# An opening reordered around whole-precision weight products, and an edge stage that builds its one-hots first

**Trace summary.** The page is one execution under the profiler, slowest core; times in us unless marked ns, Lnnn a source line. Parts: engine busy times, 40 slices in busy tenths (PEclk is TensorE's granted clock), DMA queues, the critical chain, the costliest instruction groups (busy, mean ns, idle before and its releaser), DMA issues.

```text
span 1673.7 us, 19704 instructions
## 1 busy us (share of the span) xinstructions
PE 1495.9 (89%) x7225; PEld 1195.6 (71%) x7225; DVE 887.3 (53%) x1635; ACT 536.6 (32%) x1097; POOL 313.4 (19%) x213
## 2 busy tenths in 40 slices
PE   2789997899999597798999998898799999999997
PEld 2677775678778475578888876676577677788885
DVE  5632445786524422867441356589666733256654
ACT  2322224571101022643213412447344462411110
POOL 4000002001100021524021240030411024034223
PEclk9999999999999699899999999998899999899998
DMA  5000364001003633210210112100000003011101
GB/s 162 28 18 0 102 207 160 1 26 63 27 6 137 231 121 119 88 63 21 73 44 26 37 64 73 32 26 1 1 1 20 7 1 112 1 38 50 38 25 62
DMA packets 53232, 96.80 MB, mean 58 GB/s; under 512 B 5461, under 2 KB 13705, under 8 KB 52880
## 3 DMA queue, kind: packets, MB, share of 16 engines
q1 hardware_dynamic: 49536, 88.47, 16.3%
q0 software_dynamic: 3600, 7.03, 1.6%
HBM read 69.37 MB, written 26.11 MB: 57 GB/s over the span
## 4 chain that ended last, share of the span: by engine, by line
PE 69%; DVE 16%; DMA 6%; issue 4%; ACT 4%; POOL 0%; SPq 0%; DVEq 0%; ACTq 0%; POOLq 0%
PE PS L2467 14%; PE PS L2468 14%; PE PS L2469 14%; PE PS L3087 5%; PE PS L2728 3%; PE PS L2729 3%; PE PS L2887 2%; PE PS L2665 2%; PE PS L2904 2%; DVE chmax L2356 2%; PE PS L2742 2%; PE PS L2743 2%; DMA x_mix<-xq 1%; PE PS L3066 1%; DMA x_t<-in_x_dram 1%
## 5 line engine op out<-in xcount | busy, mean ns | idle before, releaser
L3087 PE MATMUL PS<-P,VX 125*128 125x250 f32 (+3 forms) x352 | 125.2, 438 | 0.0
L2356 DVE TENSOR_REDUCE chmax<-PS 125x1 f32<-125x500 f32 (+2 forms) x144 | 76.0, 547 | 56.9 <-PE PS L3020 28.8
L1609 ACT ACTIVATE P<-PS 125x250 f32<-125x250 f32 (+3 forms) x176 | 73.7, 431 | 95.1 <-PE PS L3076 55.3
L3020 PE MATMUL PS<-KA,QA 128*125 128x500 f32 (+2 forms) x144 | 74.6, 549 | 10.2 <-DVE chmax L2356 4.8
L2742 PE MATMUL PS<-y_hi,AT 125*125 125x512 f32 x200 | 81.5, 407 | 2.4 <-DVE y_lo L2284 2.4
L1388 ACT ACTIVATE hE_was<-PS,cols 128x500 f32<-128x500 f32 (+1 forms) x48 | 29.3, 610 | 160.0 <-PE PS L2469 160.0
L2743 PE MATMUL PS<-y_lo,AT 125*125 125x512 f32 x200 | 80.6, 403 | 0.0
L3066 PE MATMUL PS<-QA,KA 128*125 128x250 f32 (+1 forms) x176 | 77.5, 440 | 2.0 <-ACT P L1609 2.0
L946 POOL TENSOR_TENSOR WA_hi<-WA_was,zero 128x2048 fp32r<-128x2048 f32 x6 | 21.7, 3624 | 303.9 <-PE PS L2665 106.8
L2030 DVE SCALAR_TENSOR_TENSOR acc<-PS,gate,acc 125x512 f32<-125x512 f32 x70 | 52.6, 751 | 41.9 <-PE PS L2469 41.8
L1181 ACT ACTIVATE LNS<-LNS 125x1 f32<-125x1 f32 x50 | 10.2, 203 | 189.7 <-DVE LNS L1649 189.6
(11 more groups left out here) (513 smaller groups left out, 4317.2 us busy)
## 6 DMA issues: line engine op xcount, KB each, us to landing
mW_was<-in_L_ffn_W_dram SPq DMA_DIRECT2D x16, 512.0 KB, 3.9
x_t<-in_x_dram SPq DMA_DIRECT2D x20, 250.0 KB
y_slots<-ysl SPq DMA_DIRECT2D x17, 256.0 KB, 2.0
W2all<-in_L_ffn_W_dram SPq DMA_DIRECT2D x8, 512.0 KB
W1all<-in_L_ffn_W_dram SPq DMA_DIRECT2D x8, 512.0 KB
x_mixed<-x_t SPq DMA_DIRECT2D x10, 250.0 KB
x_rows<-xnS SPq DMA_DIRECT2D x10, 250.0 KB
x_two<-X SPq DMA_DIRECT2D x10, 250.0 KB
```

The lines of the kernel that those rows point to most:

```text
L1609: drain(act.activation(P[g % NP][:, off:w], bank(key)[0:TILE, off:w], ACT.Exp), key)
L2356: ins = dve.tensor_reduce(chmax[:, a, i, q:q + 1], bank(key)[0:TILE, 0:piece_width(i, q)], AX_X, ALU.max)
L3020: ins = pe.matmul(o[:, 0:even_w], QA[:, h, blk(i, TILE)], KA[:, h, 500 * q:500 * q + even_w], start=True, stop=not diagonal)
L3087: ins = pe.matmul(o[:, off:w], VX[:, b, j, DH * a:DH * a + 2 * DH], P[g % NP][:, off:w], start=(j == 0), stop=(j == last_key(c)))
```

**Timings so far.**

| what | value |
|---|---|
| median of 3 runs | 1679.03 us (1677.6 to 1679.29) |
| profiled execution | 1675.44 us, span 1673.7 us |
| TensorE / VectorE / ScalarE / GpSimd busy in the span | 1495.9 / 887.3 / 536.6 / 313.4 us |
| TensorE busy from 20 to 30, 30 to 40, 60 to 70 us | 2.80, 2.80, 2.27 us |
| TensorE busy from 288 to 386 us | 88.71 of 98 us |
| DMA rate from 0 to 10 us, 10 to 20 us | 151, 244 GB/s |
| opening, one VectorE statistics (L1647) | 690 ns |
| opening, one transposition of the last weight (L2509, 128 columns) | 272 ns |
| x tile waits of VectorE in the opening (L1647 after DMA) | 18.3 us in 6 |

**Task.**

```python
# x: (1250, 512) f32; src, dst: 21250 edge ends, sorted by dst
xn = _layernorm(x, axis=-1)
x = x + gnn0(xn, edges, ...) + mix0(xn, Wq, Wk, Wv, W1, W2)
x = x + ffn0(_layernorm(x)); ...           # a second layer of the same three parts follows

def mix0(x, Wq, Wk, Wv, W1, W2):
    q, k, v = x @ Wq.T, x @ Wk.T, x @ Wv.T
    q = softmax(q, axis=-1) * dim ** -0.5
    k = softmax(k, axis=-2)
    context = einsum('bnd,bne->bde', k, v)
    x = einsum('bnd,bde->bne', q, context) + x
    return x @ W1.T @ W2.T + x
```

**Modification.** W2, in its first place in the load queue, is transposed before any row tile; W2T is kept whole (one copy). MI is now made from whole float32 W1 and W2T, with the identity added by one more matmul into the same bank, and G from whole Wv and MI. So GpSimd's splits of W1 and Wv are gone. Each row tile gets one block of MI and one of Wk's transposition (tiles 0 to 3), or one of G and one of Wq's (tiles 4 to 7); the vectors come last. Four x tiles are in flight, the normalised tile is written straight to its lasting place, and its low part is made later, between the maxima of the first key block. In the edge stage ScalarE builds its first two one-hot sets before it clears its part of AT and waits for the stores, and VectorE takes the low parts of the products beside one set later.

```diff
-        WORK = [("wt", w, ib) for w in ("k", "2") for ib in range(FB)] + [("vec",)]
-        WORK += [("mi", b) for b in range(FB)] + [("g", b) for b in range(FB)]
-        WORK += [("wt", "q", ib) for ib in range(FB)]
+        FIRST_WORK = [("wt", "2", ib) for ib in range(FB)]
+        WORK = [[("mi", b), ("wt", "k", b)] for b in range(FB)] + [[("g", b), ("wt", "q", b)] for b in range(FB)]
+        WORK += [[]] * (NT - len(WORK) - 1) + [[("vec",)]]
 # loads
-            load_x(("x", 0), xin, 0)
-            load_x(("x", 1), xin, 1)
+            sp.dma_start(raw2[:], natural(L0_mix_W2)).then_inc(raw2_in, 16)
+            load_first(0)
+            load_first(1)
+            sp.dma_start(W1p.lo32[:], natural(L0_mix_W1)).then_inc(unit_in[0], 16)
             sp.dma_start(rawk[:], natural(L0_mix_Wk)).then_inc(rawk_in, 16)
+            load_first(2)
+            load_first(3)
...
+            for i in range(WIDE, NT):
+                sp.wait_ge(ln_xnf, i - WIDE + 1)
+                load_first(i)
+                if i == WIDE:
+                    sp.dma_start(Wvr[:], natural(L0_mix_Wv)).then_inc(unit_in[1], 16)
+                elif i == WIDE + 1:
                     sp.dma_start(rawq[:], natural(L0_mix_Wq)).then_inc(rawq_in, 16)
+            load_vectors()
 # GpSimd
-            split("W1")
-            split("Wv")
 # ScalarE
+                    if w == "2":
+                        completed(act, key)
+                        drain(act.activation(W2T.lo32[:, ib, :], bank(key), ACT.Copy), key)
...
+                    act.activation(MIf[:, b, :], bank(key), ACT.Copy).then_inc(mi_whole, 1)
+                    hi(key, MI.hi[:, b, :], bank(key))
 # VectorE
-                    if i >= 2:
-                        completed(dve, ("xt", 0, i - 2))
-                        dve.wait_ge(ln_lo, i - 1)
-                    ln_norm(0, i, xt_[i % 2][:], xnf[i % 2][:])
-                    dve.wait_ge(ln_hi, i + 1)
-                    dve.tensor_tensor(xn.lo[:, i, :], xnf[i % 2][:], xn.hi32[:, i, :], ALU.subtract)\
-                        .then_inc(ln_lo, 1)
+                    ln_norm(0, i, x4_[i % WIDE][:], xn.lo32[:, i, :])
...
+            k_maxs(0, rows_low)          # rows_low(4 tiles) ahead of each of the three maxima
 # TensorE, block b of MI
-                    product(key, opened(key), [(of(W1p, al, jb, blk(key[1])), of(W2T, al, jb, al)) for jb in range(FB)])
+                    for jb in range(FB):
+                        ins = pe.matmul(o, W1p.lo32[:, jb, blk(key[1])], W2T.lo32[:, jb, :], start=(jb == 0),
+                                        stop=(jb == FB - 1), skip_group_check=True)
+                        if jb == 0:
+                            pe.matmul(o[:, blk(key[1])], ident[:], ident[:], start=False, stop=False,
+                                      skip_group_check=True)
 # TensorE, block of G
-                    product(key, opened(key), [(of(Wvp, al, eb, blk(key[1])), of(MI, al, eb, al)) for eb in range(FB)])
+                    for eb in range(FB):
+                        ins = pe.matmul(o, Wvr[:, eb, blk(key[1])], MIf[:, eb, :], start=(eb == 0),
+                                        stop=(eb == FB - 1))
 # edge stage, ScalarE: set_still(0) and set_still(1) now stand ahead of these
             act.activation(AT[:, 0:4, :], zero[...] ...).then_inc(at_zero, 1)
             act.wait_ge(wt_out[0], 16 * 3)
             act.wait_ge(wt_out[1], 16 * 3)
             carried(act, ("mo", NT - 1))
             for i in (NT - 2, NT - 1):
                 x_stored(act, ("xmix", i))
 # edge stage, VectorE
-                    for key in BESIDE[:2] if g == 0 else beside_after(g - 1) if g <= SETS else []:
+                    for key in BESIDE[:2] if g == 1 else beside_after(g - 2) if g >= 2 else []:
```

More of the change, by code:

```diff
@@ L105, in build @@
         xnT = Pair("xnT", [128, FB, N], S[2], SLOT)
-        rawk = at("rawk", [128, FB, D], F32, S[4])
+        rawk = at("rawk", [128, FB, D], F32, S[4] + 16384)
         raw2 = at("raw2", [128, FB, D], F32, S[4] + 8192)
@@ L112, in build @@
         T0 = S[4] + 32768
-        xt_ = [at(f"x_t{r}", [125, D], F32, T0 + 2048 * r) for r in range(2)]
-        xnf = [at(f"xnf{r}", [125, D], F32, T0 + 4096 + 2048 * r) for r in range(2)]
+        x4_ = [at(f"x_t{r}", [125, D], F32, T0 + 2048 * r) for r in range(WIDE)]
+        xt_ = x4_[0:2]
+        MIf = at("MIf", [128, FB, D], F32, A0)
+        Wvr = at("Wvr", [128, FB, D], F32, A0 + 16384)
         bl2B = at("bl2B", [125, D], F32, T0 + 4096)
@@ L321, in build @@
         ln_lo = sem("ln_lo")
-        mi_sum, mi_hi, mi_ready = sem("mi_sum"), sem("mi_hi"), sem("mi_ready")
+        mi_whole = sem("mi_whole")
         k_max = sem("k_max")
@@ L385, in plan_ring @@
                 ring_at[0] += 1
-        WORK = [("wt", w, ib) for w in ("k", "2") for ib in range(FB)] + [("vec",)]
-        WORK += [("mi", b) for b in range(FB)] + [("g", b) for b in range(FB)]
-        WORK += [("wt", "q", ib) for ib in range(FB)]
+        FIRST_WORK = [("wt", "2", ib) for ib in range(FB)]
+        WORK = [[("mi", b), ("wt", "k", b)] for b in range(FB)] + [[("g", b), ("wt", "q", b)] for b in range(FB)]
+        WORK += [[]] * (NT - len(WORK) - 1) + [[("vec",)]]
         def work_after(i):
-            return WORK[2 * i:2 * i + 2] if i < NT - 1 else WORK[2 * i:]
+            return WORK[i]
+        plan_ring(FIRST_WORK)
         for i in range(NT):
@@ L465, in build @@
         UNITS += [("aWv", 1), ("aWq", 0), ("aWk", 1)]
-        WIDE_STAGES = ["xn", "xm0", "xa3", "xm1"]
+        WIDE_STAGES = ["x", "xn", "xm0", "xa3", "xm1"]
         X_LOADS = ["x", "xmix", "xr2", "xq", "xa3", "xm1"]
@@ L658, in build @@
             landed[region] += 16
-            unit_no[name] = (region, landed[region], sum(u != "Wqk1" for u in unit_no) + 1)
+            unit_no[name] = (region, landed[region], sum(u not in ("W1", "Wv", "Wqk1") for u in unit_no) + 1)
         def unit_pair(name):
@@ L681, in load_x, with load_first @@
                 sp.dma_start(xt_[r][:], view[i]).then_inc(x_in[r], 16)
-            load_x(("x", 0), xin, 0)
-            load_x(("x", 1), xin, 1)
+            def load_first(i):
+                r, n = x_no[("x", i)]
+                sp.dma_start(x4_[r][:], xin[i]).then_inc(x_in[r], 16)
+            sp.dma_start(raw2[:], natural(L0_mix_W2)).then_inc(raw2_in, 16)
+            load_first(0)
+            load_first(1)
+            sp.dma_start(W1p.lo32[:], natural(L0_mix_W1)).then_inc(unit_in[0], 16)
             sp.dma_start(rawk[:], natural(L0_mix_Wk)).then_inc(rawk_in, 16)
+            load_first(2)
+            load_first(3)
             def load_vectors():
@@ L754, in _ @@
             completed(sp, ("xt", 0, NT - 1))
-            sp.wait_ge(ln_lo, NT)
+            sp.wait_ge(ln_xnf, NT)
             sp.dma_start(bl2B[:], row(L0_gnn_bl2)).then_inc(row_in, 16)
@@ L1191, in work_hi @@
                     _, w, ib = key
-                    hi(key, {"k": WA, "2": W2T, "q": WB}[w].hi[:, ib, :], bank(key))
+                    if w == "2":
+                        completed(act, key)
+                        drain(act.activation(W2T.lo32[:, ib, :], bank(key), ACT.Copy), key)
+                    else:
+                        hi(key, {"k": WA, "q": WB}[w].hi[:, ib, :], bank(key))
                 elif key[0] == "mi":
                     b = key[1]
-                    act.wait_ge(mi_sum, b + 1)
-                    act.activation(MI.hi[:, b, :], MI.lo32[:, b, :], ACT.Copy).then_inc(mi_hi, 1)
+                    completed(act, key)
+                    act.activation(MIf[:, b, :], bank(key), ACT.Copy).then_inc(mi_whole, 1)
+                    hi(key, MI.hi[:, b, :], bank(key))
                 elif key[0] == "g":
                     hi(key, G.hi[:, key[1], :], bank(key))
+            for key in FIRST_WORK:
+                work_hi(key)
             ln_sqrt(0, 0)
@@ L1206, in _ @@
                     act.wait_ge(ln_xnf, i + 1)
-                    act.activation(xn.hi[:, i, :], xnf[i % 2][:], ACT.Copy).then_inc(ln_hi, 1)
+                    act.activation(xn.hi[:, i, :], xn.lo32[:, i, :], ACT.Copy).then_inc(ln_hi, 1)
                 if i >= 1:
@@ L1276, in _ @@
             completed(act, ("mo", NT - 1))
[L1277 to L1283, removed]
             act.wait_ge(edge_ready, 1)
             fit = act.value_load(flags[0:1, 20:21], min_val=0, max_val=1)
[L1287 to L1300, removed]
             def set_still(g):
@@ L1332, in _ @@
             set_still(1)
+            act.activation(AT[:, 0:4, :], zero[0:TILE, 0:1].broadcast_to((TILE, 4 * N))
+                           .rearrange("p (j n) -> p j n", j=4), ACT.Copy).then_inc(at_zero, 1)
+            act.wait_ge(wt_out[0], 16 * 3)
+            act.wait_ge(wt_out[1], 16 * 3)
+            carried(act, ("mo", NT - 1))
+            for i in (NT - 2, NT - 1):
+                x_stored(act, ("xmix", i))
+            with act.If(fit == 0):
+                with act.Fori(0, NT) as w:
```

(61 more changed lines are left out.)

**Predicted.** The prediction took the opening to be bound by latencies, not by TensorE. Its terms, opening 25 us less, first maxima 1 us more, edge stage 5 us less, summed as 1679 - 25 + 1 - 5 = 1650 us, range 1642 to 1661.

**Effect.** New time over old: 0.9838, so faster.

The changed kernel took 1653.86 us (median of 4 runs, 1652.61 to 1658.91) against 1679.16 us before (median of 4): a ratio of 0.9838, 95% interval 0.981 to 0.9866, 25.3 us less. The profiled execution has a span of 1650.9 us (before 1673.7).

The account below looks back on a forecast made before the run.

Parts of the forecast that it names:

- the end of the opening: Opening, up to the first key block: shorter chains start that block near 61 us instead of 86, 25 us less.
- the tile: Opening: each of eight row tiles costs about 4.6 us, 37 us together; VectorE needs about 4 us per tile.
- the start: Opening: tiles can start at about 17 us, when W2, two x tiles and W1 have landed.
- a whole-float32 matmul of 512 columns at 0.88 us: MI and G blocks: estimated from 438 ns for 250 columns; four matmuls make a block, 3.5 us.
- 1 us given back at the first maxima: First key block: the low rows moved there cost about 1 us of the opening's gain.
- the stages between are unchanged: Between the opening and the edge stage: no change, with no term in the sum.
- 5 us from the edge stage: Edge stage: TensorE waits 9.3 us for `move` and 1.7 us for `still`; 5 us of this expected back.
- The strongest case to the other side: Opening: float32 matmuls at slow clock throughout, 8.5 us a tile, no edge gain, 1685 us; slower by over 0.2%: chance 0.03.

**Why the kernel became faster, and which steps of the prediction held.**

**The main cause has two halves of about equal size.** The opening reaches the first key block at 64.3 us instead of 86.05, since its chain no longer waits 7.60 us for an x tile and 7.73 us for MI's last low part, made at 67.7 us, which stood behind a row tile on VectorE. GpSimd's split of W1 is gone too; with it put back, the first MI matmul waits 8.1 us for it. Each part put back brings a wait back, as told below. The edge stage runs from its first to its last one-hot matmul in 86.7 us instead of 96.2, since TensorE waits 2.2 us for `move` and not 9.3. With the edge stage alone put back as before, the kernel took 1666.64 us. That is 12.8 us more than the changed kernel, the edge stage's part. It is 13.7 us less than the 1680.32 us of the kernel before timed beside it: what the opening is worth at the end. Each of the two is known to some 5 us.

**No single part of the opening made its gain.** With two x tiles in flight the kernel took 1665.54 us, with MI and G made from pairs split by GpSimd 1663.02 us, with the old order of work and loads 1663.61 us, against 1653.86 us. The key block then started at 73.4, 72.0 and 73.9 us. The three losses, 9.1, 7.7 and 9.6 us, add up to 26.4 us, more than the 21.75 us that all of them together brought: they are links of chains that run side by side, and each hides part of the others. With the low rows back in the loop the key block came 4.2 us later, at 68.5, but the time didn't differ (1654.73 us).

**Step: the end of the opening, forecast 61 us and 25 us gained; measured 64.3 and 21.75.** The direction and the mechanism held, and two terms were mis-sized. The first is the tile. I took TensorE as its bound and gave 4.6 us for each of eight, without a sum for it. A tile with a block of MI took 5.09 us and one with a block of G 4.71, together 39.2 us and not 37. Both are one loop through VectorE (statistics, normalising, low parts) and ScalarE (copies of 0.48 to 0.63 us, four of them in the chain of an MI tile, two in that of a G tile). I had summed VectorE's work alone, 4 us, and found it below TensorE's. But VectorE waits for ScalarE within each tile, since the low parts need the high ones, so the two add. Moving the low rows back into the loop showed it: TensorE's work was the same, every tile took 5.31 us, and the key block came 4.2 us later. TensorE was not far behind as a bound, though. It was busy for 4.74 of the 5.09 us and for all of the 4.71, so little could have been gained from VectorE and ScalarE alone. The second term is the start. The first MI matmul ran from 15.29 us, earlier than the 17 forecast, but the third x tile landed at 20.93 us, and until then only one tile's work could be done. The second tile had been there since 12.6 us; its normalising stands behind the third tile's statistics in VectorE's program. TensorE lost little by it (it idled 0.69 us before that tile), as it was still at the first MI block, at a granted clock of 0.67.

**Step: a whole-float32 matmul of 512 columns at 0.88 us.** Held: the four matmuls of a G block take 3.60 us (the trace shows them as eight records), so 0.90 us each, where a one-pass matmul takes 0.24 us. The Trainium skill, "FP8 and Floating Point Precision", section "TensorE Precision Notes", counts four passes through the array for true FP32; the trace comes near that, at 3.75 times.

**Step: 1 us given back at the first maxima.** Held for the low rows: from the key block to the first transposition took 12.6 us with them and 11.6 us without. It took 9.9 us before, though. The other 1.7 us are a cost that I had not foreseen: the granted clock was 0.85 there against 1.00, and the first matmuls took 0.42 us each, as at 1.2 GHz, and not 0.23. Before them TensorE had idled for 3.05 and then 2.24 us at the end of the opening.

**Step: the stages between are unchanged.** Their work is; their length in the profile is not, by 3.5 us. From the first key transposition to the last store of the mixing stage the same 834 matmuls took 185.4 us instead of 181.9, at a granted clock of 0.97 instead of 1.00. In five of the six kernels with one thing put back the stretch took 186.2 to 188.7 us at 0.97 or 0.96; in the sixth, with the low rows back in the loop, it took 181.8 us at 1.00. So the length follows the clock. In the changed kernel it fell to 1.2 GHz three times, behind waits of TensorE of 1.91, 3.10 and 2.38 us. The Trainium skill, "TensorE: Matmul & The Clock Gate", section "What's actually happening", says that the gate is set by how busy the array has been; the trace agrees as far as the falls all follow waits. But the wait alone doesn't decide it: the kernel before waits 1.91, 3.10 and 2.33 us at the same matmuls, and its clock stayed at 2.4 GHz. Nor is it shown that the change made the clock fall. Each profile is one execution, and 13 executions of the kernel before alone ranged from 1674.57 us at a mean clock of 0.960 to 1687.0 us at 0.951. Whether these 3.5 us belong to the changed kernel or to the execution that was profiled stays open.

**Step: 5 us from the edge stage.** The mechanism was right and the size was too small by more than half. I took half of the waits for `move` and `still`, 11.0 us in all. The stage lost 9.5 us between its first and last one-hot matmul and 2.5 us ahead of it (7.5 us after the last store, not 10.0, at a granted clock of 1.00 and not 0.83, so that part of the 2.5 may be the clock's). That makes 12 us in the trace, and 12.8 by the run with it put back. The larger part is VectorE's order: with its low parts back one set earlier, and nothing else, the kernel took 1663.87 us, and the one-hot stage 94.0 us instead of 86.7. VectorE had stood behind a high part that ScalarE made only after its own one-hots: it waited for such parts 17.2 us in all before the change, 2.9 after it and 13.7 with the order put back. The `move` tiles of the next set, which needed nothing from ScalarE, stood behind that, and TensorE's wait for them went 9.3, 2.2 and 8.6 us.

**The sum.** Forecast 1650 us, measured 1653.86: inside the range of 1642 to 1661, but partly by luck, as errors cancel: 3 us too much for the opening's gain and, in the profile, 5 us of clock and 4 us at the end of the span not foreseen, against 7 us too little for the edge stage. The strongest case to the other side, float32 matmuls at the slow clock throughout and 1685 us, did not come about. Of the float32 blocks only the first one of MI ran slow (0.67 granted from 10 to 20 us); from 20 to 60 us the clock was 0.99 to 1.00, with TensorE busy for 7.6 to 10.0 us of each ten.

**What to carry to other kernels.**

When two engines pass each tile back and forth (high part, then low part), price the tile by the length of that loop, not by the busiest engine's sum (5.09 us here, against 4.0 for VectorE's own work); a transfer issued from within the loop is part of it too, until enough tiles are in flight. In a program-ordered engine, put work that waits for nobody ahead of work that waits for another engine: moving VectorE's low parts one set later was worth 7 us in its stage and about 10 us in the whole time (known to some 5 us), for no work saved. When several links are cut at once, don't expect the parts to add: here each of three put back alone cost 8 to 10 us of the opening's 22.

**What the runs showed of the hardware that was not expected.**

The granted clock of a stretch depends on more than the stretch: the same 834 matmuls took 181.8 to 188.7 us in eight profiles of kernels that differ only elsewhere, at 1.00 down to 0.96. Waits of 1.91, 3.10 and 2.38 us were followed by a fall to 1.2 GHz in the changed kernel's profile; waits of 1.91, 3.10 and 2.33 us before the same matmuls were not in that of the kernel before. Whether that goes by kernel or by execution isn't shown, as each was profiled once.

The granted clock of a window doesn't show every slow matmul. In the kernel before it reads 1.00 from 40 to 50 us, yet the matmuls from 46.36 to 50.20 us start every 0.43 us and the same ones from 51.43 us on every 0.23. Where the clock bears on a reading, the spacing of the matmuls is the surer sign: 0.43 us for 512 columns in one pass at the lower level, 0.23 at the higher.

SyncE was held up for long by single issues, with several loads on their way: in the opening the third and fourth x loads took 2.67 and 3.87 us to issue, behind five loads, three of them of 1 MB, against a median of 0.26 over the ten. One of the last ten stores likewise took 2.81 us instead of at most 0.32 in the kernel before. Four of the eight profiles have such a store (2.67 to 2.81 us), and their spans end 14.8 to 15.0 us after the start of the last VectorE instruction; the other four end 11.1 to 11.3 us after it. That is 3.8 us of the 4.8 by which the lead shrank between the edge stage and the end of the profiled span; why it happens in some profiles is open.
